# x plus the attention result written by VectorE into the row that is sent, and a new order of the chunk steps

## The diff under test

The sum of x and the attention result goes from `residual` on VectorE directly into `row`, where ScalarE's copy wrote it before; the semaphore between them goes, and `residual` takes over the wait for the rows of two chunks before. The second norm (`stats_2`, `normed2`) reads `row` and no longer PSUM. Nearly all slots have new values. Slots are compared modulo 16 within one engine.

```diff
@@ ScalarE
-                def x1():
-                    e.wait_ge(x1_here, c.n + 1)
-                    if c.has(2):
-                        e.wait_ge(sent[c.q], 16 * J * c.round)
-                    e.activation(row[:, c.q, :, D:2 * D], ps_x[:, :].rearrange("p (j d) -> p j d", d=D), ACT.Copy)\
-                        .then_inc(x1_ready, 1)
@@ VectorE
                 def residual():
                     e.wait_ge(o_turned, c.n + 1)
+                    if c.has(2):
+                        e.wait_ge(sent[c.q], 16 * J * c.round)
...
-                    e.tensor_tensor(ps_x[:, :], ps_x[:, :], x, ALU.add).then_inc(x1_here, 1)
+                    e.tensor_tensor(row[:, c.q, :, D:2 * D], ps_x[:, :].rearrange("p (j d) -> p j d", d=D),
+                                    x.rearrange("p (j d) -> p j d", d=D), ALU.add).then_inc(x1_ready, 1)
@@ stats_2
-                        ins = e.bn_stats(stats2[:, j, :], ps_x[:, j * D:(j + 1) * D])
+                        ins = e.bn_stats(stats2[:, j, :], row[:, c.q, j, D:2 * D])
@@ normed2
-                        ins = e.tensor_scalar(xn2[:, j, :], ps_x[:, j * D:(j + 1) * D], mv2[:, j, 0:1],
+                        ins = e.tensor_scalar(xn2[:, j, :], row[:, c.q, j, D:2 * D], mv2[:, j, 0:1],
@@ the slots that concern these steps
 VECTOR_SLOTS = dict(
-    arg=(3.6, 4.91, 5.01, 5.02, 5.41, 5.42, 7.24, 7.25, 8.81, 9.84, 10.29, 10.3, 11.88, 11.89, 15.28, 15.29),
-    norm2=(24.35, 24.36, 26.59, 26.84, 26.85), ... tanh_in=-25.52, ...
-    ... first_term=21.16, residual=21.23, normed2=27.8, rows_h2=30.23, ... place_3=44.01)
+    arg=(4.87, 5.23, 5.93, 5.94, 6.03, 6.04, 6.9, 7.73, 9.54, 9.63, 9.99, 10, 12.22, 13.7, 13.71, 13.72),
+    norm2=(24.07, 24.19, 26.93, 26.94, 27.88), ... tanh_in=-25.82, ...
+    ... first_term=21.94, residual=22.33, normed2=29.06, rows_h2=32.54, ... place_3=48.37)
 POOL_SLOTS = dict(
-    weighed=(10.04, 12.94, 13.69, 13.7, 13.71, 22.48, 22.49, 24.3), send=57.89)
+    weighed=(15.16, 15.93, 15.94, 15.95, 15.98, 27.21, 29.09, 29.1), send=61.64)
```

More of the change, by code:

```diff
@@ L94 @@
 TENSOR_SLOTS = dict(
-    warm=(8.03, 9.2), reps=(1.31, 3.18, 8.04, 10.76), summed=(17.44, 17.72, 17.73, 17.74), turn=-34.04, z1=-29.77, z2=-24.33, z3=-21.18,
-    z4=-19.28, z5=-15.09, zb=11.27, zc=-13.45, s=13.45, turn_h2=27.49, back_h2=29.16, logits=39.69, ranks=41.23,
-    turn_o=20.88)
+    warm=(6.68, 7.18), reps=(1.95, 3.95, 7.06, 8.47), summed=(18.27, 18.28, 18.29, 18.3), turn=-30.8, z1=-29.51,
+    z2=-27.08, z3=-22.27, z4=-21.08, z5=-18.1, zb=9.3, zc=-13.3, s=10.2, turn_h2=26.03, back_h2=29.24, logits=37.34,
@@ L98 @@
+    ranks=40.38, turn_o=21.34)
 SCALAR_SLOTS = dict(
[L99 to L102, removed]
+    exp_1=(1.75, 2.26, 2.27, 2.28, 5.91, 5.92, 6.28, 6.29, 10.75, 10.76, 10.77, 10.78, 12.08, 12.09, 12.61, 12.68),
@@ L103 @@
+    exp_2=(2.8, 6.19, 7.05, 9.22, 11.46, 12.67, 15.46, 15.61), h1=-30.03, a1=-28.23, tanh_1=-25.26, tanh_2=-20.88,
+    tanh_3=-20.22, a3=-18.93, x_trans=-16.52, softplus_1=-14.43, softplus_2=-14.31, c_rep=-11.37, ln_var2=26.94,
+    rstd2=27.43, h2=29.92, probs=40.94)
 VECTOR_SLOTS = dict(
-    arg=(3.6, 4.91, 5.01, 5.02, 5.41, 5.42, 7.24, 7.25, 8.81, 9.84, 10.29, 10.3, 11.88, 11.89, 15.28, 15.29),
-    norm2=(24.35, 24.36, 26.59, 26.84, 26.85), normed=-34.49, cols_copy=-29.87, tanh_in=-25.52, softplus_in=-15.07,
@@ L106 @@
-    softplus_out=-12.44, dx=-11.59, cb=11.9, second_term=15.49, first_term=21.16, residual=21.23, normed2=27.8,
-    rows_h2=30.23, largest=39.4, compare=39.89, score=40.19, best=40.47, choice=41.07, denominator=40.56, gate=42.08,
-    gate_rows=42.48, tokens=33.15, place_1=43.42, place_2=42.65, place_3=44.01)
+    arg=(4.87, 5.23, 5.93, 5.94, 6.03, 6.04, 6.9, 7.73, 9.54, 9.63, 9.99, 10, 12.22, 13.7, 13.71, 13.72),
+    norm2=(24.07, 24.19, 26.93, 26.94, 27.88), normed=-33.99, cols_copy=-32.18, tanh_in=-25.82, softplus_in=-14.99,
@@ L109 @@
+    softplus_out=-12.17, dx=-12.02, cb=13.52, second_term=16.95, first_term=21.94, residual=22.33, normed2=29.06,
+    rows_h2=32.54, largest=39.65, compare=39.92, score=40.88, best=41.11, choice=41.92, denominator=41.03, gate=41.2,
+    gate_rows=42.23, tokens=32.83, place_1=44.21, place_2=43.82, place_3=48.37)
 TENSOR_ONCE = dict(
-    columns=-33.61, gate_rows=(-31.44, -27.22))
+    columns=-39.42, gate_rows=(-29.74, -25.63))
 SCALAR_ONCE = dict(
-    silu=-34.59, ln1_log=(-36.69, -22.49, -9.42, 4.21, 42.97), ln1_exp=(-35.79, -22.25, -8.15, 5.21, 45.89))
+    silu=-47.61, ln1_log=(-47.13, -21.41, -9.79, 2.83, 46.27), ln1_exp=(-35.02, -17.34, -9.27, 5.71, 46.74))
@@ L113 @@
 VECTOR_ONCE = dict(
[L114 to L118, removed]
+    silu=-44.2, columns=-36.71, constants=-27.97, padding=-28.05, gate_copy=(-18.38, -17.04), clamp_ga=(-31.65,
@@ L119 @@
+    -14.27, -12.02, -0.45, -0.44), clamp_gb=(-10.39, -5.99, -0.98, -0.97, 3.79), ln1_stats=(-47.88, -39.72, -14.19,
+    -13.78, -6.08, -6.07, 4.9, 10.97, 10.98, 12.23, 18.32, 18.47, 27.6, 35.19, 35.46, 40.76), ln1_moments=(-46.64,
+    -26.06, -12.6, -5.64, -5.63, 2.28, 14.44, 15.12, 18.47, 18.78, 23.87, 30.08, 33.14, 36.44, 43.15, 44.82),
+    ln1_variance=(-45.28, -21.55, -7.39, 3.59, 45.94), ln1_newton=(-39.94, -19.57, -5.6, 13.2, 46.94))
 POOL_SLOTS = dict(
-    weighed=(10.04, 12.94, 13.69, 13.7, 13.71, 22.48, 22.49, 24.3), send=57.89)
+    weighed=(15.16, 15.93, 15.94, 15.95, 15.98, 27.21, 29.09, 29.1), send=61.64)
@@ L359, in build @@
         o_turned = sem("o_turned")
-        x1_here = sem("x1_here")
         x1_ready = sem("x1_ready")
@@ L625, in chunk_steps @@
                     x_trans=x_trans, softplus_1=softplus_1, softplus_2=softplus_2, c_rep=c_rep,
-                    x1=x1, ln_var2=ln_var2, rstd2=rstd2, h2=h2, probs=probs)
+                    ln_var2=ln_var2, rstd2=rstd2, h2=h2, probs=probs)
             once = placed(
```

## The computation

```python
h = _layernorm(x) * (1 + ca) + sa
lifted  = tanh(relu(h @ Wl1 + bl1) @ Wl2 + bl2)
x_trans = relu(concat([h, lifted]) @ Wf1 + bf1) @ Wf2 + bf2
Bm, Cm  = x_trans @ W2 + b2, x_trans @ W3 + b3
delta   = softplus(x_trans @ W1 + b1)
h_new   = exp(-celu(delta[..., :, None] * A)) * h_prev + x_trans[..., None] * delta[..., None] * Bm[..., None, :]
x = x + ga * einsum('bln,bldn->bld', Cm, h_new)
h = _layernorm(x) * (1 + cb) + sb
...
idx, gate = argmax(h @ Wr + br), its softmax value
x = x + gb * gate * (gelu(h @ W1[idx] + b1[idx]) @ W2[idx] + b2[idx])
```

## The kernel as it stood

| what | value |
|---|---|
| median of three runs | 700.37 us (699.07 to 702.88) |
| the profiled execution | 699.58 us, span in the trace 697.8 us |
| chunk stage, 80 to 490 us | PE busy 359.5 us, DVE 342.0, ACT 356.8, POOL 326.2, of 410 us |
| expert stage, 530 to 698 us | PE 141.0 us, DVE 101.3, ACT 96.2, POOL 87.4, of 168 us |
| granted TensorE clock in 230 to 380 us | 0.97 |
| chain that ended last, by engine | PE 57%, DVE 19%, ACT 9%, issue 9% |
| a send, issue to landing (median) | 2.7 us |

### One profiled run, no edit

How to read it: one execution, slowest core, us unless ns; L and a number is a source line. 1 busy time by engine, 2 the same in 40 slices (tenths; PEclk the granted TensorE clock), 3 DMA queues, 4 the chain that set the end, 5 groups by cost and what they waited for, 6 DMA issues and landing times.

```text
span 697.8 us, 12569 instructions
## 1 busy us (share of the span) xinstructions
PE 565.9 (81%) x3476; PEld 339.8 (49%) x3476; DVE 509.0 (73%) x1375; ACT 497.7 (71%) x997; POOL 445.8 (64%) x268
## 2 busy tenths in 40 slices
PE   1756778898898998998998989858562799999992
PEld 1312323544434434444344344333222799999992
DVE  2465698888888888888888888785946366776671
ACT  1236788888989989889889899874620566666661
POOL 0001756687978979878878879795744055755573
PEclk9867999899999999999999999996865799999996
DMA  8920000010100101101101101001012535454530
GB/s 272 368 55 1 0 1 0 1 46 1 47 35 11 45 0 45 45 0 45 45 0 45 42 3 46 12 34 46 0 46 91 140 101 161 124 147 130 145 109 4
DMA packets 26205, 43.49 MB, mean 62 GB/s; under 512 B 5676, under 2 KB 17711, under 8 KB 26176
## 3 DMA queue, kind: packets, MB, share of 16 engines
q1 hardware_dynamic: 19776, 26.32, 12.8%
q0 software_dynamic: 6400, 16.82, 6.7%
HBM read 24.74 MB, written 18.91 MB: 63 GB/s over the span
## 4 chain that ended last, share of the span: by engine, by line
PE 57%; DVE 19%; ACT 9%; issue 9%; DMA 2%; POOL 1%; SPq 1%; DVEq 0%; ACTq 0%; POOLq 0%
PE ps L819 9%; DVE u L1002 7%; PE ps_d L738 6%; PE ps_o L746 5%; ACT u L583 4%; PE ps_o L829 3%; PE ps_x L829 3%; PE ps_d L829 3%; DVE row L1111 3%; PE ps L727 3%; PE ps L697 3%; PE ps L683 3%; PE ps_o L716 2%; PE ps L702 2%; PE ps L698 2%
## 5 line engine op out<-in xcount | busy, mean ns | idle before, releaser
L1233 POOL TENSOR_TENSOR u<-u,crep 128x1024 f32<-128x1024 f32 x128 | 299.8, 2365 | 147.0 <-ACT u L590 146.7
L1002 DVE SCALAR_TENSOR_TENSOR u<-ps_d,a_pos,u 128x512 f32<-128x512 f32 x256 | 181.5, 743 | 30.2 <-ACT u L583 28.3
L583 ACT ACTIVATE u<-ps_d,a_neg 128x512 f32<-128x512 f32 x256 | 161.7, 689 | 14.7 <-PE ps_d L738 11.0
L590 ACT ACTIVATE u<-u 128x1024 f32<-128x1024 f32 x128 | 133.7, 1059 | 20.0 <-DVE u L1002 20.0
L1253 POOL DMA_INDIRECT out_dram<-u x72 | 82.2, 1142 | 68.7 <-DVE u L1216 49.8
L643 ACT ACTIVATE u<-ps,x_in 128x128 f32<-128x128 f32 x288 | 82.1, 368 | 41.9 <-PE ps L819 41.8
L738 PE MATMUL ps_d<-delta,consts 32*128 32x512 f32 x512 | 80.8, 703 | 26.6 <-DVE u L1002 26.6
L1244 POOL DMA_INDIRECT rows<-row,slot x64 | 63.6, 994 | 28.1 <-issue 15.7
L727 PE MATMUL ps<-consts 128*128 128x256 f32 x224 | 65.0, 436 | 19.4 <-DVE th L958 19.4
L819 PE MATMUL ps<-u,x_in 128*128 128x128 f32 x576 | 77.9, 279 | 0.0
L819 PEld LDWEIGHTS ps<-u,x_in 128*128 128x128 f32 x576 | 71.7, 196 | 0.1
(11 more groups left out here) (169 smaller groups left out, 967.7 us busy)
## 6 DMA issues: line engine op xcount, KB each, us to landing
u<-rows SPq DMA_DIRECT2D x72, 192.5 KB, 2.5
ffn<-ffn_W_dram SPq DMA_DIRECT2D x2, 2048.0 KB, 20.2
x_in<-x_dram SPq DMA_DIRECT2D x1, 3584.0 KB, 13.8
rows<-pad SPq DMA_DIRECT2D x8, 192.5 KB, 4.7
out_dram<-u POOLq DMA_INDIRECT x72, 2.5
rows<-row,slot POOLq DMA_INDIRECT x64, 2.7
consts<-consts_dram SPq DMA_DIRECT2D x1, 760.0 KB, 4.7
x_in<-x_dram SPq DMA_DIRECT2D x2, 256.0 KB, 3.2
```

What stands on the lines that cost most here:

```text
L583: e.activation(u[:, k, qd, :], ps_d[i % NQ][:, :], ACT.Exp, scale=a_neg[:, NK * qd + k:NK * qd + k + 1]).then_inc(e_ready, 1)
L590: e.activation(two, two, ACT.Exp, scale=-1.0, bias=1.0).then_inc(g_ready, 1)
L1002: e.scalar_tensor_tensor(out=u[:, k, qd, :], in0=ps_d[i % NQ][:, :], scalar=a_pos[:, g:g + 1], in1=u[:, k, qd, :], op0=ALU.mult, op1=ALU.a ...
L1233: e.tensor_tensor(u[:, k, q0:q1, :], u[:, k, q0:q1, :], crep[:, c.q, :].unsqueeze(1).broadcast_to([P, q1 - q0, CH]), ALU.mult)\
```

## A guess before measuring

The prediction took waits between five busy engines in the chunk stage as the bound. Parallel savings on VectorE and ScalarE, counted as 0.5 us a chunk or 8 us over 16, gave 700.4 - 8 = 692.4, stated as 692.5 us, range 682 to 704.

## Timing with the edit

The kernel now needs 3.7% more time.

The changed kernel took 731.76 us (median of 4 runs, 723.81 to 745.73) where the kernel before took 699.72 us. The ratio is 1.0372, with a 95% interval of 1.0277 to 1.0468, so it is slower by 3.7%. The median above holds two runs, 735.82 and 745.73 us, that lie over 1.5% above the fastest and that the ratio leaves out; 1.0372 times 699.72 is 725.8 us. The profiled execution took 727.70 us.

What follows compares the result with a forecast made beforehand.

Steps and rivals of the forecast that it cites:

- The rest of the new order I take as neutral.: Chunk stage: slot moves other than those priced were given no gain or loss, leaving 700.4 - 8 = 692.4 us.
- Writing to SBUF in place of PSUM and reading it back for the norm should change VectorE's durations little.: VectorE's sum and second norm in the chunk stage: claimed little change in durations, with no size given.
- So VectorE waits about 0.6 us where it idled 1.33.: VectorE at `residual`: sent rows of two chunks before land about 321.1 us, `residual` due near 320.5 us.
- VectorE's hole of 1.33 us: VectorE's idle time before adding x, while TensorE turned `o`; 18.1 us over 14 chunks, to be filled by 1.40 and 0.74 us.
- The sum of 8 us: Chunk stage: VectorE's 0.7 us and ScalarE's 0.62 us per chunk, in parallel, counted as 0.5 us over 16 chunks.
- The ring of "five engines": Chunk stage, 80 to 490 us: five engines all 80 to 90% busy, with waits between them setting the pace.
- The way to the other side: Sends land later, `residual` blocks VectorE 1 us more per chunk, time near 708 us; slower overall given 0.19.

## Review

### Why the prediction was wrong

The prediction was 692.5 us, with 682 to 704 as its range; the changed kernel took 731.76 us against 699.72, a ratio of 1.0372, which puts it at 725.8 us.

**The main cause.** VectorE's step `normed` (the first norm, four `TENSOR_SCALAR` instructions of 128x128 with source and result in SBUF) came to stand where GpSimd multiplies. In the changed kernel each of its instructions that started during such a multiplication of 2.36 us ended only when that did. In seven of ten chunks of the loop the step took 5.2 to 5.3 us and not 1.1. Nine turns of the loop, one a chunk, hold six of these; there the step was busy 34.8 us, where it had been 11.1, and the loop as a whole lost 34.4 us. The proof is a pair of runs. With `normed` in a form that has one operand in PSUM and leaves out the subtraction of the mean, and the order untouched, the changed kernel took 678.7 us; the same replacement in the kernel before took 700.4 us, no different from 700.5. So the collision costs the changed kernel some 47 us (725.8 less 678.7, from different groups whose baselines agree within 1 us).

That is more than the 28.7 us by which the seven steps were stretched. Part of the rest goes with the clock. Behind each of the seven TensorE had idled 3.9 to 4.0 us, its granted clock stood at 0.50, and the next eight matrix products took 2.09 us that take 1.14 us otherwise. The mean clock of nine turns was 0.92, against 0.97 before and 0.99 without the collision, and the same 1251 matrix products took 233.4 us, 222.3 and 216.6. The Trainium skill describes such a block: "SBUF — State Buffer", section "SBUF: two separate sides", says that VectorE and GpSimd have one pair of SBUF ports in common, and that of a GpSimd instruction and a VectorE one that works in a 2-port mode or has two inputs in SBUF the one that starts first holds the pair for its whole length. The trace agrees for the case in which GpSimd starts first: the two blocked instructions looked at one by one end 0.08 us behind GpSimd's.

**"The rest of the new order I take as neutral."** This is the step that failed. It was neither costed nor bounded, though the diff moved nearly every slot on VectorE. In the trace of the kernel before `normed` took 1.24 us, most of it in a gap between GpSimd's multiplications (from 307.57 us on, with no multiplication from 307.96 to 309.63). The new slots took it from behind the 14th `arg` (-34.49) to behind the 16th (-33.99). The new order with the old code took 720.2 us (708.5 to 724.0), with `normed` at 5.2 to 5.4 us in half of the loop's chunks: the collision comes with the order. A small move doesn't heal it: with `normed` two steps earlier the changed kernel took 729.5 us.

**"Writing to SBUF in place of PSUM and reading it back for the norm should change VectorE's durations little."** Where nothing blocks it, each instruction of the second norm takes 0.335 us from the row and took 0.403 us from PSUM, 0.15 us a chunk in its loop, so for the median the sentence holds. What the sentence missed is exposure: from PSUM no instance was longer than 414 ns in any of the four kernels that read it there, while from SBUF the longest took 2.1 to 2.4 us in each of the four others. With the edit alone, in the old order, the second norm's step took 4.8 us a chunk and the kernel 762.3 us. The new order keeps it at 1.22 us in the loop, but not in three chunks outside it, where it takes 2.5 to 3.0 us.

**"So VectorE waits about 0.6 us where it idled 1.33."** The wait is for the sent rows of two chunks before. In the loop of the changed kernel that wait is absent: `residual` follows the step ahead of it at once. With the edit in the old order it is 3.0 us a chunk, 30.3 us in ten. So the wait was the right thing to look at, and its size hung on the order.

**Two `arg` and `tanh_in` were to fill VectorE's hole of 1.33 us between `first_term` and `residual`.** They do stand there, and `residual` no longer waits for TensorE. But `tanh_in`, said to come about 2 us sooner, came 0.3 us sooner in the chunk looked at (3.68 us behind the start of `o` for 4.00), for the hole moved: VectorE now waits for ScalarE's first exponential, 42.1 us from 150 to 480 us where it was 12.3. Even with the collision away it is 31.3 us, against 28.1 us before for this wait and the one for TensorE together (12.3 and 15.8).

**The sum of 8 us.** With the collision away the turn of a chunk is 26.65 us for 27.26, so 0.6 us a chunk; 0.5 had been counted. Over nine turns that is 5.5 us. The loop begins 10.9 us earlier (its first `gate_rows` at 154.89 us for 165.83) and the tail gives another 6.7 us. The gain that the change was capable of is thus some 22 us (700.5 less 678.7), mostly outside the steps that the prediction priced, and the collision ate it more than twice over. Much of it goes with TensorE's clock: ahead of the loop the same 492 matrix products took 106.2 us at a granted clock of 0.96 where they took 115.7 at 0.88, and in nine turns 216.6 us for 222.3. Why the new order gets the higher clock was not tested. The ring of "five engines" that are 80 to 90% busy has four in the table before, at 80 to 88%.

**The way to the other side** was named as the sends that land late, 708 us. In the loop of the changed kernel `residual` did not wait for them; the way was the collision, and it was a longer one.

### What to carry to other kernels

When a diff moves steps on VectorE, list its instructions whose operands all lie in SBUF (here the `TENSOR_SCALAR` of both norms) and ask of each which GpSimd instruction runs beside it; in a step of four short ones, two lost a whole GpSimd instruction each. The step with an operand in PSUM was never stretched here, so a move of data from PSUM to SBUF must be priced with its exposure as well as its median. An order found for a kernel holds for the operand places it was found with, and a stall of TensorE can be dearer than its length: behind each of the seven here of 3.9 to 4.0 us the clock was halved.

### What the runs showed of the hardware that was not expected

- The blocked instruction doesn't wait for a pause of GpSimd. Between two `weighed` that follow without a gap one VectorE instruction ends (at 317.19 us, 0.13 us after the second had begun at 317.06), and the next is blocked for the full 2.43 us.
- The form with all operands in SBUF wins little for its exposure: a `TENSOR_SCALAR` of 128x128 took 338 ns, a `SCALAR_TENSOR_TENSOR` with one input in SBUF and one in PSUM 334 ns. The Trainium skill, "VectorE: DVE Perf Modes", section "Mode 2×_2P — use both read ports for one tensor", has two results a cycle for such a one-source form. No gain over the other form shows here at 128 columns; against the same form reading PSUM (403 ns) the trace has 17% less.
- `BATCH_NORM_STATS2` reading SBUF was never blocked: 264 to 291 ns in 64 instances of the changed kernel. At 302.92 us four of them ran in 0.86 us while a multiplication of GpSimd began at 303.02.
- Whether a chunk's first norm collides goes with TensorE's clock just ahead of it. In the three chunks that stayed free the clock was 0.57 to 0.60 there and GpSimd's multiplication began 1.8 us behind the norm; in the seven that collided it was 1.00 and 0.46 or 0.47 us. That a slow TensorE delays ScalarE's exponential and with it GpSimd fits this and was not tested. The clock fell to 0.50 without a collision too: in five places of nine turns of the kernel before.
- Two things weren't tried: a full form of `normed` with an operand in PSUM (the one tried leaves out the mean), and one instruction in place of four. The form tried changed the operation together with the place of an operand; that the place is enough is seen on the second norm, a `TENSOR_SCALAR` from PSUM whose longest instance took 414 ns.
